# One sort into 39 tiles and sends to the tokens' rows, one at a time, in a two-layer adaLN mixture-of-experts kernel

### What is the reference?

```python
# layer 0: top 2 of 8 experts
logits = xf @ router_w.T
topk_probs, topk_idx = jax.lax.top_k(softmax(logits), 2)
topk_probs = topk_probs / jnp.sum(topk_probs, axis=-1, keepdims=True)
combine = zeros((N, E)).at[jnp.arange(N)[:, None], topk_idx].add(topk_probs)
h = gelu_new(jnp.einsum('nc,ech->neh', xf, w_fc) + b_fc)
out = jnp.einsum('neh,ehc->nec', h, w_proj) + b_proj
y = jnp.einsum('nec,ne->nc', out, combine)
# layer 1: top 1 of 8
idx = jnp.argmax(router_probs, axis=-1)
h = relu(einsum('te,td,edf->tf', onehot, xn, W1) + b1[idx])
y = (einsum('te,tf,efd->td', onehot, h, W2) + b2[idx]) * gates
```

### What was edited?

The two sorts of the first layer become one sort of at most 39 tiles: 19 full far tiles at least, tiles with far rows and near rows of one expert, then near tiles. Each row carries its destination (place of the token, plus N for its second expert) beside its 128 values. A finished tile is sent by indirect DMA to those rows of a buffer of 2N rows, padding rows being out of bounds and dropped, and the two rows of each token are loaded back by direct DMAs: the far ones after tile 34, the near ones after tile 39. In both layers a send waits until the preceding one has landed. The near routing is spread over tiles 2 to 7 of the loop, whose first 12 tiles are unrolled, and the copies of the first weights take turns in four buffers instead of two. VectorE computes more for the places. In the second layer the conversion of the destination drops out, since it is an integer in the row. The diff, cut to its core:

```diff
-TFAR = tiles_bound(2 * (N - NATT))
-TNEAR = tiles_bound(2 * NATT)
-T0 = TFAR + TNEAR
+T0 = tiles_bound(2 * N)
+
+TFULL = (2 * (N - NATT) - NE * (P - 1) + P - 1) // P
+TMIXED = 2 * (N - NATT) // P + NE
 T1 = tiles_bound(N)
-SORTED = {"far": (0, TFAR), "near": (TFAR, T0), "all": (0, T1)}
...
-ROW1 = D + REST
+IDX, GATE = D, 2 * D + 1
+NOWHERE = 1 << 20
+
+PRO = {0: 12, 1: RING}
+NBOUND = 3 * NE
+
+NEAR_AT = 9
...
-                def store_tile(k, c):
-                    sp.dma_start(dst[:, bass.ds(RING * k + c, 1), :], ys[:, c % RING, :]).then_inc(
-                        sem(f"ys_stored{c % RING}"), 16)
-
                 def load_rest(k, c):
-                    sp.dma_start(rest[:, c % RING, :], src[:, bass.ds(RING * k + c, 1), D:ROW1]).then_inc(
+                    n = (2, REST)[l]
+                    sp.dma_start(rest[c % RING][:, 0:n], src[:, bass.ds(RING * k + c, 1), D:D + n]).then_inc(
                         sem(f"rest_loaded{c % RING}"), 16)
-
-
 
                 def step(k, c):
 
                     sp.wait_ge(sem("xs_used"), RING * k + (c + 1) + tiles_before(l))
                     load_tile(k, c + RING)
 
-                def finish(k, c):
-
-                    sp.wait_ge(sem("ys_ready"), RING * k + (c + 1) + tiles_before(l))
-                    if l == 0:
-                        store_tile(k, c)
-                    else:
-                        load_rest(k + 1, c)
-
-                def rounds(lo, hi):
+                def next_rest(k, c):
+
+                    sp.wait_ge(sem(f"ys_sent{c % RING}"), 16 * (k + (c // RING + 1 + earlier(l, c % RING))))
+                    load_rest(k + 1, c)
...
+                def wait_sent(tiles):
+
+                    for r in range(RING):
+                        sp.wait_ge(sem(f"ys_sent{r}"), 16 * len(range(r, tiles, RING)))
+
+                def load_back(q):
+
+                    lo, hi = ARRIVAL[q]
+                    for k, y in enumerate((y0, y1)):
+                        sp.dma_start(y[:, lo:hi, :], back[k * N + lo * P:k * N + hi * P, :].rearrange("(j p) c -> p j c", p=P)
+                                     ).then_inc(sem(f"back_loaded{q}"), 16)
...
+                    if l == 0 and t == TMIXED + RING - 1:
+
+                        wait_sent(TMIXED)
+                        for q in range(len(CHUNKS["far"])):
+                            load_back(q)
+                if l == 0:
+                    wait_sent(T)
+                    load_back(len(CHUNKS["far"]))
+                    load_experts(sp, 1)
 
             sorted_tiles(0)
-
-            sp.wait_ge(sem("ys_ready"), T0)
-
-            for k in range(2):
-                sp.wait_ge(sem(f"gathered_near0_{k}"), 16 * NA)
...
-            def scatter_rows(g, l):
-
-                lo, hi, experts = GROUPS[g]
+            def ready_to_send(g, l):
                 pool.wait_ge(sem("slots_" + g), 1)
                 pool.wait_ge(sem("rows_" + g), len(CHUNKS[g]) if l else 1)
                 if l:
                     pool.wait_ge(sem("gates_all"), 1)
                 pool.wait_ge(sem(f"cleared{l}"), 16 * clears(l))
-                sent = 0
-                for j in range(lo, hi):
-                    for k in range(experts):
-                        if g == "far" and sent:
-                            pool.wait_ge(sem("scattered_" + g), 16 * sent)
-                        sent += 1
-                        pool.indirect_dma_start(ROWS[l], bass.IndirectOffsetOnAxis(ap=posu[:, k, j:j + 1], axis=0),
-                                                token_rows[:, j, 0:WIDTH[l]], None).then_inc(sem("scattered_" + g), 16)
-
-            def gather_rows(g):
-
-
-                for r in range(RING):
-                    pool.wait_ge(sem(f"ys_stored{r}"), 16 * len(range(r, SORTED[g][1], RING)))
-                for q, (lo, hi) in enumerate(CHUNKS[g]):
-                    for j in range(lo, hi):
-                        for k in range(GROUPS[g][2]):
-                            if j > lo:
-                                pool.wait_ge(sem(f"gathered_{g}{q}_{k}"), 16 * (j - lo))
-                            pool.indirect_dma_start((y0, y1)[k][:, j, :], None, back0[0:SORTED[g][1] * P, :],
-                                                    bass.IndirectOffsetOnAxis(ap=posu[:, k, j:j + 1], axis=0)
-                                                    ).then_inc(sem(f"gathered_{g}{q}_{k}"), 16)
-
-
+
+            def send_row(g, l, k, j):
+
+                pool.indirect_dma_start(ROWS[l], bass.IndirectOffsetOnAxis(ap=posu[:, k, j:j + 1], axis=0),
+                                        token_rows[:, j, 0:WIDTH[l]], None).then_inc(sem("scattered_" + g), 16)
+
+            def send_tile(l, t):
+
+                r = t % RING
+                n = t // RING + 1 + earlier(l, r)
+                where, rows_ = ((back, 2 * N), (out_rows, N))[l]
+                pool.wait_ge(sem(f"rest_loaded{r}"), 16 * n)
+                pool.wait_ge(sem(("ys_biased", "ys_ready")[l]), t + 1)
+                if t:
+
+                    q = (t - 1) % RING
+                    pool.wait_ge(sem(f"ys_sent{q}"), 16 * ((t - 1) // RING + 1 + earlier(l, q)))
+                pool.indirect_dma_start(where, bass.IndirectOffsetOnAxis(ap=target[r], axis=0),
+                                        ys[:, r, :], None, bounds_check=rows_ - 1, oob_is_err=False
+                                        ).then_inc(sem(f"ys_sent{r}"), 16)
...
-            scatter_rows("far", 0)
-            scatter_rows("near", 0)
-            gather_rows("far")
-            gather_rows("near")
-            scatter_rows("all", 1)
+            ready_to_send("far", 0)
+            sent = 0
+            for k in range(2):
+                if k:
+
+                    pool.wait_ge(sem("scattered_far"), 16 * sent)
+                    set_places(NA, NT, N)
+                    pool.wait_ge(sem("places_set"), 3)
+                for j in range(NA, NT):
+                    if j > NA:
+                        pool.wait_ge(sem("scattered_far"), 16 * sent)
+                    send_row("far", 0, k, j)
+                    sent += 1
+
+            for t in range(NEAR_AT):
+                send_tile(0, t)
+            ready_to_send("near", 0)
+            for k in range(2):
+                if k:
+
+                    pool.wait_ge(sem("scattered_near"), 16 * NA)
+                    set_places(0, NA, N)
+                    pool.wait_ge(sem("places_set"), 4)
+                for j in range(NA):
+                    send_row("near", 0, k, j)
+                    send_tile(0, NEAR_AT + NA * k + j)
+            for t in range(NEAR_AT + 2 * NA, T0):
+                send_tile(0, t)
+            pool.wait_ge(sem("scattered_near"), 16 * 2 * NA)
+            set_places(0, NT, 0)
+            pool.wait_ge(sem("places_set"), 5)
+            ready_to_send("all", 1)
+            for j in range(NT):
+                send_row("all", 1, 0, j)
             for t in range(T1):
-                r = t % RING
-                pool.wait_ge(sem("ys_ready"), t + 1 + tiles_before(1))
-                pool.indirect_dma_start(out_rows, bass.IndirectOffsetOnAxis(ap=target[:, r:r + 1], axis=0),
-                                        ys[:, r, :], None, bounds_check=N - 1, oob_is_err=False
-                                        ).then_inc(sem(f"ys_sent{r}"), 16)
+                send_tile(1, t)
...
-            def gated(q, name):
+            def gated(q):
 
                 lo, hi = ARRIVAL[q]
+                act.wait_ge(sem(f"back_loaded{q}"), 32)
                 for k, y in enumerate((y0, y1)):
-                    act.wait_ge(sem(f"gathered_{name}_{k}"), 16 * (hi - lo))
                     for j in range(lo, hi):
...
                     pe.wait_ge(sem("hg_ready"), t + 1 + tiles_before(l))
                     if not isinstance(t, int) or t >= 2:
-                        pe.wait_ge(sem("ys_ready"), t - 1 + tiles_before(l))
+                        pe.wait_ge(sem("ys_biased"), t - 1 + tiles_before(l))
                     for n in range(NB):
...
                 turn_x(0, 1)
-                up(0, 0)
-                up(0, 1)
-
-                e = ids(0, 2)
+                for t in range(PRO[l]):
+                    up(0, t)
+                    turn_x(0, t + 2)
+                    if t % RING == 2:
+                        e = ids(t - 2, RING)
+                    if t >= 2:
+                        down(0, t - 2, e[(t - 2) % RING])
+                    if l == 0:
+                        if t == 1:
+                            near_turned()
+                        if t == 2:
+                            near_logits()
+                        if t == 5:
+                            count("near")
                 if l == 0:
-                    router0("near")
-                    down(0, 0, e[0])
-                    count("near")
-                    down(0, 1, e[1])
-                    pe.wait_ge(sem("counts_read"), 2)
-                turn_x(0, 2)
-                turn_x(0, 3)
```

(241 more changed lines are left out.)

90 lines of the change are left out of this document (50 added, 40 removed).

### What does the profiler show before the change?

The page is one execution under the profiler, slowest core; times in us unless marked ns, Lnnn a source line. Parts: engine busy times, 40 slices in busy tenths (PEclk is TensorE's granted clock), DMA queues, the critical chain, the costliest instruction groups (busy, mean ns, idle before and its releaser), DMA issues.

```text
span 470.9 us, 7933 instructions
## 1 busy us (share of the span) xinstructions
PE 317.5 (67%) x2189; PEld 232.2 (49%) x2190; DVE 305.7 (65%) x884; ACT 178.4 (38%) x345; POOL 167.4 (36%) x267
## 2 busy tenths in 40 slices
PE   2666886789817899689999999205635400689970
PEld 2552225332413324579999999103534300588870
DVE  6597968994399980676566566644898770276760
ACT  1144442237302274145545454528106500343430
POOL 9572861900334453021000046771000067044460
PEclk9785568555965569779999999756795555699995
DMA  2599400000000000112212233215500013333210
GB/s 75 119 396 372 155 3 0 1 1 1 23 23 28 22 18 29 40 44 83 71 56 73 61 89 84 68 50 202 217 0 1 1 56 109 82 79 84 68 53 0
DMA packets 36217, 34.57 MB, mean 73 GB/s; under 512 B 6259, under 2 KB 26949, under 8 KB 36192
## 3 DMA queue, kind: packets, MB, share of 16 engines
q1 hardware_dynamic: 32432, 26.83, 18.4%
q0 software_dynamic: 3712, 7.44, 5.4%
q10 hardware_dynamic: 48, 0.00, 0.0%
HBM read 19.92 MB, written 14.79 MB: 74 GB/s over the span
## 4 chain that ended last, share of the span: by engine, by line
PE 44%; DVE 23%; DMA 9%; issue 8%; POOL 6%; ACT 5%; SPq 2%; DVEq 1%; POOLq 0%; ACTq 0%
PE ps L1147 11%; PE ps L1158 9%; PE ps L984 6%; DMA wide<-back,posu 4%; DVE mx L1618 4%; PE ps L979 4%; PE ps L959 4%; POOL rows L537 3%; DMA y<-back,posu 2%; PE ps L935 2%; ACT wide L705 2%; PE ps L1006 2%; DVE stats L1283 1%; SPq L272 1%; PE ps L1137 1%
## 5 line engine op out<-in xcount | busy, mean ns | idle before, releaser
L537 POOL DMA_INDIRECT rows<-token_rows,posu x48 | 52.6, 1096 | 147.7 <-DVE token_rows L1541 58.6
L1756 DVE TENSOR_TENSOR hb<-ps,b_in 128x512 f32<-128x512 f32 x69 | 47.6, 689 | 66.0 <-PE ps L1147 60.4
L1147 PE MATMUL ps<-xsT,w_now 128*128 128x128 f32 x552 | 78.5, 288 | 6.5 <-DVE w_now L1748 2.4
L1147 PEld LDWEIGHTS ps<-xsT,w_now 128*128 128x128 f32 x552 | 70.2, 200 | 11.8 <-issue 4.7
L1158 PE MATMUL ps<-w_out,hg 128*128 x552 | 74.6, 280 | 1.5 <-ACT hg L788 1.2
L1158 PEld LDWEIGHTS ps<-w_out,hg 128*128 128x128 f32 x552 | 68.5, 196 | 1.8 <-issue 1.8
L788 ACT ACTIVATE hg<-hb 128x512 f32<-128x512 f32 x69 | 43.4, 630 | 49.0 <-DVE hb L1756 48.3
L1618 DVE TENSOR_REDUCE mx<-ps 128x2 f32<-128x512 f32 (+2 forms) x48 | 44.4, 949 | 5.4 <-PE ps L959 5.1
L959 PE MATMUL ps<-feat,qs 64*128 64x281 bf16 (+2 forms) x128 | 33.3, 431 | 12.0 <-DVE mx L1618 7.6
L1137 PE MATMUL ps<-ident,xs 128*128 128x128 f32 x69 | 19.4, 290 | 31.3 <-DMA xs<-rows 31.3
L550 POOL DMA_INDIRECT y<-back,posu x16 | 15.7, 984 | 67.5 <-DMA back<-ys 60.7
(11 more groups left out here) (349 smaller groups left out, 528.6 us busy)
## 6 DMA issues: line engine op xcount, KB each, us to landing
rows<-zeros SPq DMA_DIRECT2D x22, 256.0 KB, 6.1
xs<-rows SPq DMA_DIRECT2D x69, 64.0 KB, 1.8
back<-ys SPq DMA_DIRECT2D x46, 64.0 KB, 1.5
w_in<-in_L_ffn_w_fc SPq DMA_DIRECT2D x1, 2048.0 KB, 14.4
w_in<-in_L_ffn_W SPq DMA_DIRECT2D x1, 2048.0 KB, 8.5
rest<-rows SPq DMA_DIRECT2D x23, 65.0 KB, 1.9
token_rows<-in_L_attn_x SPq DMA_DIRECT2D x1, 832.0 KB, 8.5
wmod<-in_L_wmod SPq DMA_DIRECT2D x2, 384.0 KB, 4.7
```

The lines of the kernel that those rows point to most:

```text
L537: pool.indirect_dma_start(ROWS[l], bass.IndirectOffsetOnAxis(ap=posu[:, k, j:j + 1], axis=0), token_rows[:, j, 0:WIDTH[l]], None).then_inc ...
L1147: mm = pe.matmul(ps[:, c % RING, n * P:(n + 1) * P], w_now[:, c % 2, n * P:(n + 1) * P], xsT[:, c % 2, :], start=True, stop=True)
L1756: v.tensor_tensor(hb[:, c % 2, :].rearrange("p (b t) -> p b t", b=NB), ps[:, c % RING, :].rearrange("p (b t) -> p b t", b=NB), b_in[:, l, ...
```

### How long did it take before?

| | |
|---|---|
| median of 3 executions | 477.42 us (477.33 to 478.16) |
| the profiled execution, its own time | 472.78 us |
| its span in the trace | 470.9 us |
| TensorE matmul busy | 317.5 us, 67% of the span |
| VectorE busy | 305.7 us, 65% |
| ScalarE busy | 178.4 us, 38% |
| GpSimd busy | 167.4 us, 36% |
| chain that ended last | TensorE 44%, VectorE 23%, DMA 9%, issue 8%, GpSimd 6% |

### Faster or slower?

The kernel now needs 8.5% more time.

The changed kernel took 517.67 us (median of 10 executions, 515.12 to 520.8) against 477.18 us of the kernel before (median of 10): a ratio of 1.0855, 95% interval 1.082 to 1.089. It is slower by 40.5 us, where 479 us were forecast. The profiled execution took 516.94 us, with a span of 515.2 us. The profiled execution of the kernel before, 472.78 us, was shorter than its median, so the two spans differ by a little more, 44.3 us.

What follows compares the result with a forecast made beforehand. Both loops were taken as held by chained sends, about 2.52 us apart: the first layer gains 9 to 10 us, the second loses 9.6, about nothing in sum; 1.5 us for TensorE's clock gives 479 us, range 469 to 488.

Steps and rivals of the forecast that it cites:

- both loops would be held by the sends: Both layers' tile loops: each send waits for the last one's landing, and this, not TensorE, sets the pace.
- The pace of such a chain, taken as 2.52 us: Sends in both layers: landing of 2.3 us plus restart of about 0.25 us, start to start.
- The second layer, a loss of 9.6 us forecast: Second layer's sends: 22 steps of 2.52 us are 55.4 us, against 45.8 before.
- The first layer, a gain of 9 to 10 us forecast: First layer's end: near rows at 310, 2 us more for far rows' work, so 312 against 321.74.
- 3 us for all that stands between sends: First layer's loop: 3 us for the near scatters between the 39 sends, beside 98 us of sends.
- 206 forecast for the first tile: First layer's first output tile: 206 instead of about 204, for some ten small VectorE operations, estimated at 2 us.
- the tail behind the last near row: First layer's end: 3 us to load near rows back, 2 us more for far rows' gating, sums and normalisation.
- removing 7 of 46 tiles and 32 gathers is worth more than the 39 new sends: Whole change: tiles and gathers removed against chained sends added; layers sum to about nothing, chance of faster 0.38.
- 1.5 us for a lower TensorE clock: Both loops: TensorE idle a fifth of each step, so its granted clock may sink; 1.5 us added.

### Why was the prediction wrong?

The forecast was 479 us, about no change; measured were 517.67 us, slower by 8.55%. The main cause is that each send of a finished tile waits until the one before has landed: without that wait the same kernel took 470.03 us.

1. **That both loops would be held by the sends: right.** With the wait for the landing taken out of both layers the kernel took 470.03 us instead of 517.67; taken out of the second layer alone 492.1 us; and put into the second layer of the old kernel, with nothing else changed, it made 500.02 us of 477.6 (the last two are single executions).

2. **The pace of such a chain, taken as 2.52 us: this is the step that failed.** The forecast took it from the far scatters of the old trace, 0.97 + 1.54 = 2.51 us from start to start, and added to the sends' landing of 2.3 us the scatters' restart of about 0.25 us. The landing was right: 2.3 us in the median. The Trainium skill, in "DMA: Bandwidth & Descriptors", section "Anatomy of one DMA — SWDGE (gpsimd) path", fits a DMA issued by GpSimd with 2.0 us plus its bytes by 436 GB/s, an estimate of 2.15 us for the 64 KB of a tile; the trace comes near, with 2.1 us at the least and 2.3 in the median. What was mis-sized was the restart: 0.84 us, so that a step is 3.1 us. A far scatter has one wait, and it rides on the DMA instruction; a send has three waits and a bound for its rows, and its landing wait sits on a separate semaphore instruction, with a register move between it and the DMA. The 0.71 us of issue then begin only after the landing. With the bound set once ahead of the loop and the landing wait on the DMA itself, the restart was 0.26 us and the kernel took 493.23 us: 24.4 of the 40.5 us hung on that. The place of the wait matters more than the register move: in that kernel, which has no such move, a send for which VectorE came last, its wait on the semaphore instruction, still had the 0.71 us of issue ahead of it. The old trace held the warning: a send with a bound that had been waiting for VectorE started 0.73 us after the sequencer's instruction of its own line, as the chain of waits of the kernel before shows:

```profile
453.01 0.03 POOLq L635
453.04 0.73 issue
453.76 0.46 POOL out L635
```

3. **The second layer, a loss of 9.6 us forecast: it lost 23.9 us.** The 23 sends went from 45.9 to 69.8 us between first and last. 22 steps at 3.1 us explain 68.2 us, and two landings, of 2.8 and 3.0 us, give most of the rest.

4. **The first layer, a gain of 9 to 10 us forecast: it lost 18.8 us.** The last gating of the near rows began at 340.68 instead of 321.74, where 312 was forecast, and ended at 341.56 instead of 322.72. 38 steps of 3.1 us are 117.8 us; the sends took 129.3. The forecast gave 3 us for all that stands between sends; it was 11.5 us. Some 3.4 of them are the pause at the near rows (a send at 252.19, the next at 258.66), and the others lie at the start and at the end: early sends at 204.38 and 208.95 are 4.6 and 4.3 us ahead of the next, one at 308.07 lands after 3.34 us, and two at 318.75 and 323.86, beside the loads of the far rows, after 4.26 and 3.08 us. The start (first send at 204.38, 206 forecast for the first tile) and the tail behind the last near row were about right.

5. **That removing 7 of 46 tiles and 32 gathers is worth more than the 39 new sends: true only without the wait.** Freed of it the changed kernel beat the old one by just 7.6 us (477.6 - 470.03), though seven tiles at 2.04 us are 14.3 us. Up to the send at 251.09 us its first loop took 3.3 us a tile, with the near routing between the first tiles and a pause until the near rows are scattered and loaded; only behind that it ran at 2.05. What these two cost one by one was read from the trace and not tried.

6. **1.5 us for a lower TensorE clock: not tested by itself.** Its fall came as forecast: the mean granted clock was 0.87 in the first layer's loop and 0.89 in the second's, against 0.97 and 1.00 before, with TensorE busy for two thirds of the second layer's loop. But TensorE's share of the chain fell from 44% to 20%: a slower matmul mostly ended ahead of the landing that was waited for. So the cost looks small, but no run gives it.

### What carries over to other kernels?

A chain in which each DMA waits for the last to land is priced by landing plus restart, and the restart has to be read from the same form of instruction with the same waits, not from a neighbour that looks alike. Look in the chain of waits for the pieces between a landing and the next start: a sequencer line of its own ahead of a long piece of issue (0.71 us here) says that the wait isn't on the DMA. And where such a chain isn't needed for correctness, leave several under way: here the buffers of the ring were enough of a limit, and one wait cost 47.6 us (517.67 - 470.03).

### What was unexpected of the hardware?

- Between a semaphore instruction or register move and the indirect DMA behind it the traces show about 0.7 us of issue. These are hidden when the wait that ends last is on the DMA instruction (0.26 to 0.27 us from landing to start) and exposed when it is on an instruction ahead of it (0.84 us in the changed kernel, and 0.71 us of issue after VectorE's result in the kernel without the register move).
- A send landed late when the far rows were being loaded back beside it (six DMAs of 256 KB and two of 64 KB): after 4.3 us in the changed kernel, 5.4 us in the one with the wait on the DMA and 4.6 us in the one without the wait, where the medians are 2.3, 2.4 and 2.3 us.
